# A three-layer compressed interaction tower on one core: 20 instead of 16 split tiles a block, rings of three, and layer 0 moved whole to the end of layer 1

## The edit

The number of split tiles a block goes from 16 to 20 (10 in layer 1, 10 in layer 2); GpSimd makes 12 instead of 8 of the lows, VectorE 8 as before. The ring of highs goes from two to three slots; VectorE makes a group's low one group later instead of two. Layer 0 of the next block stands whole around the end of layer 1. `sum01` moves from behind the first product group of layer 2 to just ahead of it. The slots of highs and lows now start anew with each layer. The buffer `turned` is halved and is filled and written in two stages, with the transposes at other groups.

```diff
-         1: {1: "pool", 3: "dve", 5: "pool", 7: "dve", 9: "pool", 11: "dve", 13: "pool", 15: "dve"},
-         2: {1: "pool", 3: "dve", 5: "pool", 7: "dve", 18: "pool", 9: "dve", 11: "pool", 13: "dve"}}
+         1: {1: "pool", 3: "dve", 5: "pool", 7: "pool", 18: "dve", 9: "pool", 11: "dve", 12: "dve", 13: "pool", 15: "pool"},
+         2: {1: "pool", 3: "dve", 4: "dve", 5: "pool", 7: "pool", 18: "dve", 9: "pool", 10: "pool", 11: "dve", 13: "pool"}}
 P_RING, B_RING = 8, 4
-H_RING, L_RING = 2, 3
-LOW_LAG, PASS_LAG = 2, 2
-AHEAD, REST_AT = 3, 2
+H_RING, L_RING = 3, 3
+LOW_LAG, PASS_LAG = 1, 2
+AHEAD = 4
-TURN_AT = {4 + 2 * r: r for r in range(4)}
+TURN_AT = {2: 0, 4: 1, 7: 2, 9: 3}
+STAGE_AT = 6
     def half(b):
-        two = layer(2, b)
-        return two[:REST_AT] + layer(0, b + 1)[AHEAD:] + two[REST_AT:] + with_next(b + 1)
+        return layer(2, b) + with_next(b + 1)
     def with_next(b):
         one, zero = layer(1, b), layer(0, b + 1)
-        return one[:-1] + zero[:1] + one[-1:] + zero[1:AHEAD]
+        return one[:-1] + zero[:1] + one[-1:] + zero[1:]
...
         for g in groups:
+            if g.tiles[0] == 0:
+                highs = lows = 0
...
-        turned = sb("turned", [P, 2 * D * BB])
+        turned = sb("turned", [P, D * BB])
...
-            def write_block(bt, i, rounds):
-                sp.wait_ge(s_x0t, rounds)
...
+            def write_stage(t, h):
+                sp.wait_ge(s_x0t, t * (D // 4) + 2 * h + 2)
+                for i in range(2):
+                    for twice in (1, 0):
+                        sp.dma_start(block_rows(t * 2 + i)[twice * F:(twice + 1) * F, h * BANK:(h + 1) * BANK],
+                                     x0t[:, i].rearrange("p d b -> p (d b)")).then_inc(s_dram, 16)
...
+                    if turned is not None and at == STAGE_AT:
+                        write_stage(turned, 0)
                 if turned is not None:
-                    write_x0(turned, (turned + 1) * (D // 4))
-                    sp.wait_ge(s_dram, turned * 64 + 32)
+                    write_stage(turned, 1)
+                    sp.wait_ge(s_dram, turned * 128 + 32)
...
-                        if r == 0:
-                            act.wait_ge(s_dram, before * 64 - 32)
+                        if r % 2 == 0:
+                            act.wait_ge(s_dram, before * 128 - 96 + 32 * r)
                         copy_x0t(r, before * (D // 4))
...
                         lows_made = n
+                    if g.layer == 2 and g.tiles[0] == 0:
+                        sum01(run.block(n))
...
-                    if not run.prologue and l == 2 and g.tiles == GROUPS[l][0]:
-                        sum01(b)
```

More of the change, by code:

```diff
@@ L142, in half @@
     def half(b):
-        two = layer(2, b)
-        return two[:REST_AT] + layer(0, b + 1)[AHEAD:] + two[REST_AT:] + with_next(b + 1)
+        return layer(2, b) + with_next(b + 1)
     def with_next(b):
         one, zero = layer(1, b), layer(0, b + 1)
-        return one[:-1] + zero[:1] + one[-1:] + zero[1:AHEAD]
+        assert len(zero) == AHEAD
+        return one[:-1] + zero[:1] + one[-1:] + zero[1:]
     def n_tiles(groups, what):
@@ L158, in apart @@
         return [Group(groups[0].layer, (t,), groups[0].block) for t in groups[0].tiles] + groups[1:]
-    prologue = apart(layer(0, 0)) + apart(layer(1, 0)) + layer(0, 1)[:AHEAD]
+    prologue = apart(layer(0, 0)) + apart(layer(1, 0)) + layer(0, 1)
     body = half(0) + half(1)
@@ L169, in cin_tower @@
             g.slot = 2 * (n + ahead) % P_RING
-        highs_before = lows_before = 0
-        if groups is prologue:
-            highs_before, lows_before = -n_tiles(prologue, split) % H_RING, -n_tiles(prologue, cut) % L_RING
         for g in groups:
+            if g.tiles[0] == 0:
+                highs = lows = 0
             for k, t in enumerate(g.tiles):
                 if split(g.layer, t):
-                    g.high_slot[k] = highs_before % H_RING
-                    highs_before += 1
+                    g.high_slot[k] = highs % H_RING
+                    highs += 1
                 if cut(g.layer, t):
-                    g.low_slot[k] = lows_before % L_RING
-                    lows_before += 1
+                    g.low_slot[k] = lows % L_RING
+                    lows += 1
         assert not n_tiles(groups[-max(LOW_LAG, PASS_LAG):], cut)
-    assert n_tiles(body, split) % H_RING == 0 and n_tiles(body, cut) % L_RING == 0
     class Run:
@@ L212, in count, with back, high_user, low_user @@
             return first + n_tiles(self.groups[:n + 1], what) - rest
[L214 to L220, removed]
+        def back(self, n, k, fits):
+            for m in range(n, -1 if self.prologue else -len(pairs) - AHEAD, -1):
+                for i in reversed(range(len(self.same(m).tiles) if m < n else k)):
+                    if fits(self.same(m), i):
                         return m, i
             return None
-        def last_user(self, n, slot):
[L226 to L230, removed]
+        def high_user(self, n, k):
+            slot = self.groups[n].high_slot[k]
+            return self.back(n, k, lambda g, i: g.high_slot.get(i) == slot)
+        def low_user(self, n, k):
+            slot = self.groups[n].low_slot[k]
+            return self.back(n, k, lambda g, i: g.low_slot.get(i) == slot)
+        def last_user(self, n, slot):
+            return self.back(n, 0, lambda g, i: g.slot + i == slot)
         def same(self, m):
@@ L274, in cin_tower @@
         emb = sb("emb", [P, F, D])
-        turned = sb("turned", [P, 2 * D * BB])
-        x0t = turned[0:F, :].rearrange("p (i d b) -> p i d b", i=2, d=D)
+        turned = sb("turned", [P, D * BB])
+        x0t = turned[0:F, :].rearrange("p (i d b) -> p i d b", i=2, d=D // 2)
+        x0t_first = [block[0:F, :].rearrange("p (d b) -> p d b", d=D) for block in (turned, x0b[:, 0, :])]
         dense_t = turned[MAPS:MAPS + DENSE, 0:B]
@@ L532, in rest_of_x0b @@
                         load_x0b(b, t)
-            def write_block(bt, i, rounds):
-                sp.wait_ge(s_x0t, rounds)
[L536 to L540, removed]
+            def write_stage(t, h):
+                sp.wait_ge(s_x0t, t * (D // 4) + 2 * h + 2)
                 for i in range(2):
-                    write_block(bt, i, rounds)
+                    for twice in (1, 0):
+                        sp.dma_start(block_rows(t * 2 + i)[twice * F:(twice + 1) * F, h * BANK:(h + 1) * BANK],
+                                     x0t[:, i].rearrange("p d b -> p (d b)")).then_inc(s_dram, 16)
             sp.wait_ge(s_wsum, 1)
@@ L561, in one_half @@
                 b = run.b0 + i
-                for n, g in zip(run.find(2, i), GROUPS[2]):
+                for at, (n, g) in enumerate(zip(run.find(2, i), GROUPS[2])):
                     sp.wait_ge(s_prod, run.products(n))
@@ L579, in _ @@
             one_half(run, 0, None)
-            sp.wait_ge(s_prod, run.products(run.find(0, 1)[-1]))
+            sp.wait_ge(s_prod, run.products(-1))
             direct = P - MAPS
@@ L617, in lows_of @@
                     if pool_low(g.layer, t):
-                        user = run.nth_back(cut, n, k, L_RING)
+                        user = run.low_user(n, k)
                         if user:
@@ L685, in copy_x0t @@
                 act.wait_ge(s_turned, before + r + 1)
-                act.activation(x0t[:, :, 4 * r:4 * r + 4, :].rearrange("p i d b -> p d i b"),
+                act.activation(x0t[:, :, 4 * (r % 2):4 * (r % 2) + 4, :].rearrange("p i d b -> p d i b"),
                                spare[r % 2][0:F, :].rearrange("p (d i b) -> p d i b", d=4, i=2),
@@ L700, in copy_turns @@
                     act.wait_ge(s_turned, r + 1)
-                    act.activation(x0t[:, i, dims, :], bank[0:F, :].rearrange("p (d b) -> p d b", b=BB), ACT.Copy
+                    act.activation(x0t_first[i][:, dims, :], bank[0:F, :].rearrange("p (d b) -> p d b", b=BB), ACT.Copy
                                    ).then_inc(s_x0t, 1)
@@ L706, in write_rows @@
                 for twice in (1, 0):
-                    act.dma_start(block_rows(i)[twice * F:(twice + 1) * F, :], x0t[:, i].rearrange("p d b -> p (d b)")
+                    act.dma_start(block_rows(i)[twice * F:(twice + 1) * F, :], x0t_first[i].rearrange("p d b -> p (d b)")
                                   ).then_inc(done, 16)
@@ L774, in groups @@
                             act.wait_ge(s_prod, run.products(n))
-                            user = run.nth_back(split, n, k, H_RING)
+                            user = run.high_user(n, k)
                             if user:
@@ L800, in groups @@
                         if r == 0:
-                            act.wait_ge(s_dram, before * 64 - 32)
+                            act.wait_ge(s_dram_first, 2 * 16)
+                        if r % 2 == 0:
+                            act.wait_ge(s_dram, before * 128 - 96 + 32 * r)
                         copy_x0t(r, before * (D // 4))
```

## The computation

```python
e = jnp.stack([tbl_f[ids[:, f]] for f in range(39)], axis=1)        # 512 x 39 x 16, f32
x0 = xk = e
for idx, (W, b) in enumerate([(w0, b0), (w1, b1), (w2, b2)]):       # W: 39 x K x 128, K = 39, 64, 64
    z = relu(jnp.einsum('bhd,bkd,hks->bsd', x0, xk, W) + b[None, :, None])
    if idx != 2:
        xk = z[:, :64, :]; direct.append(z[:, 64:, :])
    else:
        direct.append(z)
logit = jnp.sum(jnp.concatenate(direct, axis=1), axis=-1)           # 512 x 256
h = jnp.concatenate([logit, dense_ctx], axis=1)                     # 512 x 272
h = relu(h @ W_top1 + b_top1); h = relu(h @ W_top2 + b_top2)
y = h @ W_top3
```

## Where the time went without the edit

| | before |
|---|---|
| median of runs | 719.97 us |
| time of the profiled execution, its span | 715.07 us, 713.3 us |
| TensorE matmul busy | 671.3 us (94%) |
| VectorE busy | 576.1 us (81%) |
| ScalarE busy | 241.7 us (34%) |
| GpSimd busy | 322.4 us (45%) |
| products of layers 1 and 2 (L999), mean of one group of two tiles | 2266 ns, x161 |
| low part by GpSimd (L622), by VectorE (L950), mean | 2478 ns x64, 1428 ns x64 |
| high part by ScalarE (L783), mean | 1053 ns, x128 |
| share of the ending chain: PE, DVE, DMA, ACT | 69%, 6%, 6%, 6% |

### One profiled run, no edit

How to read it: one execution, slowest core, us unless ns; L and a number is a source line. 1 busy time by engine, 2 the same in 40 slices (tenths; PEclk the granted TensorE clock), 3 DMA queues, 4 the chain that set the end, 5 groups by cost and what they waited for, 6 DMA issues and landing times.

```text
span 713.3 us, 7612 instructions
## 1 busy us (share of the span) xinstructions
PE 671.3 (94%) x2047; PEld 371.9 (52%) x2047; DVE 576.1 (81%) x371; ACT 241.7 (34%) x314; POOL 322.4 (45%) x207
## 2 busy tenths in 40 slices
PE   6677989999989998999989998999989998999998
PEld 6533545555445545555545545555555544554455
DVE  7755969988799959897899959896989969994680
ACT  1223324251353225141443226242433235233321
POOL 6473883168455952188456852141222312230220
PEclk9888999999999999999999999999999999999999
DMA  7799959975599529974699429973799339930000
GB/s 206 177 245 236 249 156 237 238 192 166 118 229 235 168 77 236 235 211 124 152 233 238 145 75 236 235 209 101 171 232 245 114 95 240 247 82 0 0 1 0
DMA packets 50391, 121.01 MB, mean 170 GB/s; under 512 B 11234, under 2 KB 22844, under 8 KB 50261
## 3 DMA queue, kind: packets, MB, share of 16 engines
q1 hardware_dynamic: 42839, 115.88, 64.9%
q10 hardware_dynamic: 3212, 3.77, 1.6%
q0 software_dynamic: 4320, 1.11, 1.6%
HBM read 118.17 MB, written 4.91 MB: 173 GB/s over the span
## 4 chain that ended last, share of the span: by engine, by line
PE 69%; DVE 6%; DMA 6%; ACT 6%; issue 5%; SPq 5%; ACTq 1%; POOL 1%; DVEq 0%; POOLq 0%
PE banks L1103 65%; DVE prod L999 5%; SPq L516 3%; DMA x0b<-x_dram 3%; ACT high L783 3%; ACT banks L740 2%; DMA w_rows<-in_L_rec_w_dram 2%; DVE sums L919 1%; PE banks L1209 1%; DMA x_dram<-turned 1%; ACTq L462 1%; PE banks L1203 1%; PE banks L1202 1%; POOL low L622 1%; SPq L509 1%
## 5 line engine op out<-in xcount | busy, mean ns | idle before, releaser
L1103 PE MATMUL banks<-prod,w_whole 128*128 128x512 f32 (+1 forms) x928 | 432.2, 601 | 11.0 <-DVE prod L999 10.7
L999 DVE TENSOR_TENSOR prod<-x0rep,banks 128x2048 f32<-128x2048 f32 (+1 forms) x161 | 360.1, 2266 | 66.0 <-ACT banks L740 45.3
L622 POOL TENSOR_TENSOR low<-prod,high 128x1024 fp32r<-128x1024 f32 x64 | 158.6, 2478 | 316.0 <-ACT high L783 240.4
L1103 PEld LDWEIGHTS banks<-prod,w_whole 128*128 128x128 f32 (+1 forms) x928 | 176.6, 192 | 179.0 <-issue 158.5
L609 POOL DMA_INDIRECT emb<-in_tbl_dram,ids_sb x135 | 162.9, 1207 | 52.8 <-issue 32.4
L783 ACT ACTIVATE high<-prod 128x1024 fp32r<-128x1024 f32 x128 | 133.0, 1053 | 151.7 <-DVE prod L999 76.9
L1103 PE MATMUL banks<-high,w_high 128*128 128x512 f32 x256 | 124.3, 566 | 14.8 <-ACT high L783 14.6
L950 DVE TENSOR_TENSOR low<-prod,high 128x1024 fp32r<-128x1024 f32 x64 | 91.4, 1428 | 11.4 <-ACT high L783 10.5
L1103 PE MATMUL banks<-low,w_high 128*128 128x512 f32 x256 | 89.6, 441 | 2.9 <-DVE low L950 2.9
L1103 PEld LDWEIGHTS banks<-high,w_high 128*128 128x128 f32 x256 | 46.9, 190 | 80.1 <-issue 50.2
L740 ACT ACTIVATE banks<-banks,bias 64x512 f32<-64x512 f32 (+1 forms) x80 | 49.7, 647 | 99.7 <-PE banks L1103 98.8
(11 more groups left out here) (78 smaller groups left out, 182.2 us busy)
## 6 DMA issues: line engine op xcount, KB each, us to landing
x0rep<-x_dram SPq DMA_DIRECT2D x312, 256.0 KB, 10.7
x0b<-x_dram SPq DMA_DIRECT2D x49, 468.0 KB
x0a<-x_dram SPq DMA_DIRECT2D x7, 468.0 KB
emb<-in_tbl_dram,ids_sb POOLq DMA_INDIRECT x135
x_dram<-turned SPq DMA_DIRECT2D x12, 156.0 KB
w_cols<-in_L_rec_w_dram ACTq DMA_DIRECT2D x1, 760.5 KB
w_rows<-in_L_rec_w_dram ACTq DMA_DIRECT2D x1, 760.5 KB
x_dram<-turned ACTq DMA_DIRECT2D x4, 156.0 KB
```

Source lines behind the costliest of these rows:

```text
L622: pool.tensor_tensor(low[:, g.low_slot[k], :], prod[:, g.slot + k, :], high[:, g.high_slot[k], :].bitcast(F32), ALU.subtract).then_inc(s_l ...
L999: dve.tensor_tensor(dst, in0, in1, ALU.mult).then_inc(s_prod, 1)
L1103: mm = pe.matmul(z[l][:, cols], weights, data[:, cols], start=start, stop=stop)
```

## Forecast, written ahead of the run

TensorE, busy 94% of the span, was taken to bound the kernel, VectorE (81%) next. Gains of 11 + 10 us, less some 4 us for prologue weights, contention and GpSimd's queue, gave 17 us off: 703 us, 8 in 10 between 691 and 716.

## Measured

Change in run time: +14.1%.

The kernel became slower: 820.48 us (four runs, 818.93 to 821.02) against 719.67 us before (a fourth run moved that median from 719.97), a ratio of 1.1405 (95% interval 1.1377 to 1.1433). The profiled execution's span went from 713.3 to 818.6 us. The first lines are from the page of the kernel after: busy times with their share of the span, the granted clock in 40 slices, the chain that ended last, and two groups each of TensorE and VectorE, with the idle time ahead of them at the end of the line.

A forecast was written before the change was run, and what follows sets the result against it.

The forecast's parts named there:

- with a third high slot and earlier lows I count half of that as saved: End of layer 1: half of TensorE's 2.7 us a block wait for highs saved, 1.3 us a block, about 10 us.
- The rival: VectorE's earlier, more numerous lows through a ring of three wait for TensorE: 6 us a block lost, some 745 us; slower 0.09.
- The estimate of 1.5 us a group in four groups: Loss per group in the slower case, giving 6 us a block against 2.7 saved.
- The rival's other half: In the slower case, ScalarE's third copy waits for the first staged write behind the broadcast loads; no separate size or chance.
- The splits' 11 us: TensorE: a tile turned from whole to split saves 0.34 us, four a block 1.36 us, eight blocks 11 us.
- fall on engines: GpSimd's four more lows a block (2478 ns each) and ScalarE's four more highs (1053 ns) meet engines busy 45% and 34%.
- VectorE's idle time at the end of layer 1: A 6.53 us hole for the evacuation takes direct sum and layer 0's last product, freeing 3.15 us of VectorE a block.

## Looking back

### Why the prediction was wrong

The prediction was 703 us, faster with a chance of 0.82, and the range ended at 716; measured were 820.5 us.

**The main cause: making VectorE's lows one group earlier, together with 20 split tiles and three slots of lows.** With the lag put back to two and all else kept, the kernel took 728.5 us; with the 16 split tiles put back and the lag of one kept, 740.9 us; with both put back 729.0 us. Only the combination costs 92 us. VectorE works in order. Its low needs a high, which ScalarE makes, and a slot, which TensorE frees with its pass over the low of three cut tiles ago, and that pass comes two groups behind. With 11 cut tiles a layer instead of 9, and the low asked for one product earlier, VectorE stands and waits while the product that TensorE needs next is still to be made. VectorE's waits for TensorE's passes ahead of its lows were 51.3 us, with the lag of two 1.4 us; its waits for highs there were 57.2 and 18.8 us. A fourth slot of lows, at the price of one of highs, brought the time to 777.4 us and the wait for passes to 23.9 us. So the slots carry a part of the loss; how the rest divides between late highs and GpSimd's hold on VectorE was not told apart.

**The step that failed: "with a third high slot and earlier lows I count half of that as saved".** "That" is TensorE's wait for highs, and the prediction booked half of it as 10 us of gain. Instead this wait rose from 14.6 to 39.8 us a launch, and TensorE's wait for VectorE's products from 10.7 to 52.8 us. With the 16 tiles, lag and layer order of before, what was left of the change (third high, early direct sum, staged writes) took 718.2 us, 0.9992 of before, so no gain of the third high shows there. The earlier low was, with 20 tiles, the largest cost of all. What should have been checked in the source is the order of VectorE's queue: moving a waiting instruction ahead puts its wait ahead of the product.

**The rival was right in kind and much too small.** The prediction named the early lows and the ring of three as the way to slower, at 6 us a block and 745 us, with a chance of 0.09 for any slowing. It was 12.2 us a block for the lag with 20 tiles. The estimate of 1.5 us a group in four groups added up single waits. The waits closed to a loop (one of 1.61 us led to TensorE's 3.27 us and back to VectorE's 6.16 us). In six blocks a low and a product of layer 0, which GpSimd slowed from 2.29 to 4.47 us, stood ahead of layer 1's last product and kept TensorE waiting for 4.42 us. And TensorE's clock fell behind such waits: about 8 us of the 12.2 are TensorE's idle time, about 4 us are the same matmuls slower, at a mean granted clock of 0.94 instead of 0.99. The rival's other half, that ScalarE's copy waits for the staged write, is not borne out: the kernel after shows no such wait, and the run at 718.2 us shows 18.6 us of it without losing time.

**The splits' 11 us did not reach the end.** With the lag of two and layer 0 in its new place, 20 instead of 16 split tiles brought TensorE's busy time from 680.3 to 668.6 us; but the time was 728.5 against 729.0 us, and TensorE's idle time rose from 48.9 to 57.2 us of the span. With layer 0 in its old place the busy time did not fall (671.7 against 671.1 us), and the 20 tiles cost 13 us (731.1 against 718.2). The granted clock differs between these runs (0.967 to 0.978), so the 11 us are not cleanly shown even on TensorE. The prediction held that four more lows of GpSimd "fall on engines" with room. It left out that others wait for them: GpSimd's lows carry 12% of the chain that ended last in the run at 728.5 us and 9% in that at 731.1 us, against 1% before. It also left out that they slow VectorE's: with layer 0 in its old place 64 lows took 1768 ns each beside 12 lows of GpSimd a block, and 1408 ns beside 8. In the kernel after a low of 1.22 us takes 2.48 us when GpSimd subtracts at the time (412.59 to 415.07 us, GpSimd until 413.99). The Trainium skill, page "SBUF — State Buffer", section "Who interferes with whom", says that a VectorE instruction with two inputs in SBUF contends with a GpSimd instruction that reads SBUF, and that one with at most one input there, outside the two-port performance modes, does not. The trace agrees: the lows, with both inputs in SBUF, are slowed, and the products of layers 1 and 2, with one input in PSUM, kept their 2265 ns against 2266 before.

**VectorE's idle time at the end of layer 1 was filled, as predicted, without a gain.** VectorE's products waited 4.1 us for the evacuations of layers 0 and 1 instead of 45.3 us. But layer 0's new place let ScalarE stand in its evacuation, while TensorE waits 2.63 us for the first highs of layer 2, four times a launch. With 16 split tiles and the lag of two the new place took 729.0 us against 718.2 us for the old one; with 20 tiles 728.5 against 731.1 us. These waits are not the 10.8 us by themselves: TensorE's idle time is only 3.2 us longer in the new place, and its busy time 9.2 us, for as many matmuls at a lower granted clock (0.967 against 0.978). Why the clock is lower there stays open.

### What to carry to other kernels

Before moving an instruction ahead in an engine's order, list what it waits for and which instruction it now stands in front of: if the releasing engine needs that one first, the two engines wait for each other in turn. More work through a ring of fixed size and an earlier request for its slots are two changes of the same quantity, so they have to be tried apart as well as together; here, with layer 0 in its new place, the one cost nothing and the other 12 us, and both together 92 us. An engine that is busy only half of the time is not free if it slows the neighbour that sets the pace.

### What the runs showed of the hardware

- A wait of 3.27 us on TensorE, with little work in the 4 us around it (0.73 us busy), was followed by a granted clock of 0.50, the level of 1.2 GHz, and passes that start 0.86 us apart instead of 0.47 us; in the window from 426 to 430 us it still was 0.57, although the engine was busy throughout since 420 us. In the same trace the six waits of 4.42 us were followed by a granted clock of 0.52 to 0.72 over the next 6 us; of four waits of 2.63 us two were followed by 0.72 and two by 1.00.
- VectorE's subtraction of two SBUF operands, 1.22 us alone, took 2.48 and 2.55 us beside one of GpSimd: it ended a little over 1 us behind GpSimd's end (413.99 and 415.07 us; 428.46 and 429.55 us). All 28 lows of VectorE in that trace that began over 0.3 us before the end of a GpSimd subtraction ended 1.08 to 1.09 us behind it, so VectorE waited for GpSimd rather than shared with it. The products with one input in PSUM took 2.27 to 2.29 us with such a subtraction beside them and without.
